# A linear attention stage cut into two unrolled halves around the sparse experts, with the routing in the first and the gathers in the second

## The chip, the cores and the metric

The kernel runs on one core of a Trainium2 chip. The time is that of one execution on the device in microseconds (us), and the figure to forecast is the median of such runs. The engines are called by the names of the profile: PE is TensorE, with PEld its weight loads, DVE is VectorE, ACT is ScalarE, POOL is GpSimd, SP is the engine that issues most transfers. The letter q behind a name is that engine's own instruction queue.

## What is computed

The input x has 4 batches of 512 tokens of 256 features. With xn the layer-normalised x, the output is x + L(xn) + F(xn).

```
L: q = relu(xn Wq), k = relu(xn Wk), v = xn Wv        32 heads of 64
   out = (q (k^T v)) / max(q . sum(k), 1e-6)            per head
   L = out Wo + bo
F: r = xn + causal grouped attention of rmsnorm(xn)     16 query heads, 4 key heads of 128
   h = rmsnorm(r) * ln2
   p = softmax(h gate^T); the 4 largest of p + bias choose the experts, out of 32
   F = r + sum over the 4 of weight * expert(h) + shared(h)
   expert(h) = (silu(h Wg) * (h Wu)) Wd                 256 -> 128 -> 256
```

Everything is float32. The kernel splits each factor of a matrix product into a high and a low part and makes three matmuls of it (`mm3`, lines 108 to 112): ScalarE rounds the high part, VectorE or GpSimd subtracts to get the low one.

## The kernel before

The stages run one behind the other, each as a block that all engines leave together (`Kernel.__init__`, lines 149 to 169): `normalise`, `grouped_attention`, `route`, `shared_expert`, `sparse_experts`, `linear_attention`, `finish`. While the attention runs, SP packs the experts' weights into one array in memory and clears the array of expert rows (lines 905 to 916).

`route` (line 1287) turns the attention's result back to rows, takes its root mean square, scales it, forms the logits in full float32 (line 1506) and finds for each token four experts and four places in the array of expert rows. VectorE does this as one string of operations, each waiting for the one before (`then`, line 1415); a search for one of the four places is four operations (`choose` and lines 1462 to 1464). GpSimd then scatters the rows by 64 indirect transfers, one for each 128 tokens and choice (`scatter`, line 1530): 16 in `route` and 48 in the block of `shared_expert`, whose matmuls are over while the scatters go on.

`sparse_experts` (line 1645) takes tiles of 256 rows of one expert each. The number of steps is fixed (lines 48 to 51): 63 tiles at most, 3 of lag, rounded up to a multiple of 4, which is 68. A step loads 256 rows and one expert's 384 KB of weights and stores 256 rows.

`linear_attention` (line 300) loops over 4 groups of heads (512 columns) and, written out in the loop's body, over 4 batches. For a group and a batch TensorE's order is: kv of the batch before, keys, transposes of the scaled queries of the batch before, two tiles of queries, its m (kv times Wo), keys by rows, two tiles of queries, key sum, and the output product of the batch before (lines 734 to 762). The part that is finished one batch later is done once with zeros at the start and once more behind the loop. VectorE's order is at lines 644 to 664: low halves as they come, then the norms of the four query tiles, which need the key sum, then the output's addition. GpSimd scales each query tile by its norm (line 459) and issues one gather of expert rows behind it (line 462); VectorE adds the gathered rows, weighted, to a row sum that starts at x (lines 570 to 582), and ScalarE stores the sums. The weights of a group are loaded by SP at the start of its iteration into two buffers, rounded by ScalarE (line 491) and subtracted by VectorE (line 586) ahead of the keys that need them; those of values and output follow in the first batch. PSUM has eight banks, taken in turn: a tile's bank is that of the tile eight places earlier, and TensorE waits until that one is read (`Ring.claim`).

Of the kernel before, what the change touches and what calls it, by code (L numbers as in the profile page):

```python
# [18 lines left out]
F32 = mybir.dt.float32  # L19
# [28 lines left out]
MAX_TILES = (T * TOPK - E) // XT + E  # L48
# [65 lines left out]

class Kernel:


    def __init__(self, nc, ins, out):
        self.nc, self.ins, self.out = nc, ins, out
        dram = lambda name, shape, dt: nc.dram_tensor(name, shape, dt).ap()  # L120
        self.xn_rows, self.moe_rows = dram("xn_rows", [T, QD], F32), dram("moe_rows", [P + T, QD], F32)

        self.w_rows = dram("expert_weights", [E, P, EW], F32)

        self.xs, self.ys = dram("expert_rows", [(STEPS + UNROLL) * XT, QD], F32), dram("expert_out", [STEPS * XT, QD], F32)
        with ExitStack() as ctx:
            self.ctx = self.stage_sems = ctx
# [3 lines left out]

            self.x_hi, self.x_lo = self.sem("x_hi"), self.sem("x_lo")
# [9 lines left out]
            self.xT = [sb(ctx, f"xT_{s}", [P, C, T], F32R) for s in ("hi", "lo")]  # L142
            with ExitStack() as near:
# [9 lines left out]
            with ExitStack() as rows:  # L153
                self.xr = [sb(rows, f"xr_{s}", [P, C, T], F32R) for s in ("hi", "lo")]
                self.scattered = self.sem("scattered")
                self.xr_rows = sb(rows, "xr_rows", [P, NT, QD], F32)
                before = nc.snapshot_sems()
# [142 lines left out]
    def linear_attention(self, mem):  # L300
        nc, sb, stage, ps, ins = self.nc, self.sb, self.stage, self.ps, self.ins
        accT, ident = self.accT, self.ident
        W = ("k", "q", "v", "o")
        xT = self.xT
        xn = [sb(mem, f"lin_xn_{s}", [P, NT, QD], F32R) for s in ("hi", "lo")]
        raw = sb(mem, "lin_raw", [P, 2, 1024], F32)
        w = [sb(mem, f"lin_w_{s}", [P, 4, 1024], F32R) for s in ("hi", "lo")]
        k = [sb(mem, f"lin_k_{s}", [P, TB, GRP], F32R) for s in ("hi", "lo")]
# [22 lines left out]
        def wi(name, part, c, a, b):  # L331
            return w[part][:, W.index(name), :].rearrange("p (c n) -> p c n", c=C)[:, c, a:b]
# [1576 lines left out]
```

## Time and profile before

| | us |
|---|---|
| median of 3 runs | 1514.6 |
| lowest and highest | 1512.33, 1516.73 |
| the profiled execution's own time | 1513.03 |
| its span, first to last instruction | 1511.2 |
| TensorE busy in the span | 1294.9 |
| VectorE busy | 1080.1 |
| ScalarE busy | 801.3 |
| GpSimd busy | 669.3 |

The profile is of one execution. Start times in its rows count from the start of the span. A row of the timeline gives the start, the time of the merged instructions, the engine, the line of the kernel, the operation, what it writes and reads, and how many were merged; behind it in brackets the engine's idle time just before, and whose work ended it. "Issue" there is idle time for which the profile shows no other cause. In a table of stretches each engine has its busy time and, in brackets, the number of its instructions; PEclk is the share of the full clock that TensorE was granted.

### The profile page before, as it was taken

To read this page: it belongs to the slowest core of one execution; us is meant where nothing else is said; L and a number is where in the kernel's file an instruction comes from. 1 tells how busy PE (TensorE), PEld (TensorE's weight loads), DVE (VectorE), ACT (ScalarE), POOL (GpSimd) and SP (SyncE) were. 2 spreads that over 40 slices of the span, in tenths; PEclk is the share of its full clock that TensorE was granted. 3 is DMA by queue.
4 is the path that set the end of the run, shared out by engine and by line. 5 is a ranking of instruction groups with operands and counts; after the bars stand their busy time and mean duration, and the time that the engine had idled before them with its cause. 6 is when DMAs were issued, how large, how long until landed. Compare 5 with 4: busy or idle time off the path is not lost. (4 is left out here: it accounts for less than half of the span.)

```text
span 1511.2 us, 25829 instructions
## 1 busy us (share of the span) xinstructions
PE 1294.9 (86%) x7565; PEld 1132.7 (75%) x7565; DVE 1080.1 (71%) x2286; ACT 801.3 (53%) x1843; POOL 669.3 (44%) x734
## 2 busy tenths in 40 slices
PE   3899989997999899972407999969989989998995
PEld 3688868876888688751307999958878878887885
DVE  7688878886888788828306888857766767676765
ACT  3677767766767677743105778733434334333431
POOL 2455545644555456523774555563312322232321
PEclk9999999998999999985758999979999999999998
DMA  5000000000796100000227999952110111101103
GB/s 172 19 15 1 1 25 15 1 2 19 282 331 198 41 1 1 1 4 31 101 101 267 352 337 355 349 181 61 31 57 24 56 40 51 49 25 60 35 17 126
DMA packets 90997, 144.89 MB, mean 96 GB/s; under 512 B 10224, under 2 KB 49680, under 8 KB 90896
## 3 DMA queue, kind: packets, MB, share of 16 engines
q1 hardware_dynamic: 81728, 122.63, 23.8%
q0 software_dynamic: 6720, 18.88, 4.0%
q10 hardware_dynamic: 2448, 2.23, 0.4%
q8 instruction: 39, 0.64, 0.2%
q14 instruction: 62, 0.51, 0.1%
HBM read 92.20 MB, written 64.09 MB: 103 GB/s over the span
## 5 line engine op out<-in xcount | busy, mean ns | idle before, releaser
L942 POOL TENSOR_TENSOR gqa_prob<-gqa_prob,gqa_rinv 128x128 f32<-128x128 f32 (+3 forms) x260 | 213.6, 851 | 215.2 <-DVE gqa_rinv L1134 215.2
L459 POOL TENSOR_TENSOR lin_qn<-lin_q,lin_rn 128x512 f32<-128x512 f32 x64 | 74.9, 1171 | 314.9 <-DVE lin_rn L600 313.7
L995 ACT ACTIVATE gqa_prob<-ps,gqa_nmax 128x128 f32<-128x128 f32 (+3 forms) x260 | 133.5, 526 | 68.1 <-DVE gqa_nmax L1106 68.1
L935 POOL TENSOR_TENSOR gqa_t<-gqa_swap,sinr 128x512 f32<-128x512 f32 x80 | 103.9, 1300 | 73.2 <-ACT gqa_swap L981 72.3
L1106 DVE CUSTOM_DVE_ANT_0 ps<-ps,mask 128x128 f32<-128x128 f32 (+3 forms) x260 | 119.4, 518 | 19.0 <-PE ps L112 18.5
L110 PE MATMUL ps<-lin_w_hi,xT_hi 128*128 128x512 f32 x256 | 106.4, 416 | 17.8 <-DVE lin_w_lo L586 17.7
L110 PE MATMUL ps<-gqa_k_hi,gqa_q_hi 128*128 128x128 f32 (+3 forms) x260 | 91.4, 352 | 23.6 <-DVE gqa_q_lo L1128 14.0
L1144 DVE TENSOR_TENSOR gqa_pT_lo<-ps,gqa_pT_hi 128x512 fp32r<-128x512 f32 (+1 forms) x198 | 105.8, 586 | 0.0
L112 PE MATMUL ps<-lin_w_hi,xT_lo 128*128 128x512 f32 x256 | 102.8, 401 | 0.0
L111 PE MATMUL ps<-lin_w_lo,xT_hi 128*128 128x512 f32 x256 | 102.7, 401 | 0.0
L110 PE MATMUL ps<-gqa_pT_hi,gqa_v_hi 128*128 128x512 f32 (+3 forms) x268 | 86.1, 321 | 10.9 <-DVE gqa_pT_lo L1144 10.9
L1005 ACT ACTIVATE gqa_pT_hi<-ps 128x512 fp32r<-128x512 f32 (+1 forms) x198 | 89.3, 531 | 0.1
L1000 ACT ACTIVATE gqa_q_hi<-gqa_rot 128x512 fp32r<-128x512 f32 x64 | 40.5, 632 | 89.9 <-DVE gqa_rot L1122 89.9
L1745 POOL TENSOR_TENSOR ex_wd_lo<-ex_fetched,ex_wd_hi 128x256 fp32r<-128x256 f32 x68 | 50.0, 736 | 84.9 <-ACT ex_wd_hi L1765 84.9
L112 PE MATMUL ps<-gqa_pT_hi,gqa_v_lo 128*128 128x512 f32 (+3 forms) x268 | 87.5, 327 | 0.0
L111 PE MATMUL ps<-gqa_pT_lo,gqa_v_hi 128*128 128x512 f32 (+3 forms) x268 | 87.4, 326 | 0.0
L111 PE MATMUL ps<-gqa_k_lo,gqa_q_hi 128*128 128x128 f32 (+3 forms) x260 | 87.0, 335 | 0.0
L112 PE MATMUL ps<-gqa_k_hi,gqa_q_lo 128*128 128x128 f32 (+3 forms) x260 | 87.0, 334 | 0.0
L1249 PE MATMUL ps<-ident,gqa_prob 128*128 128x128 f32 x660 | 85.5, 276 | 1.7 <-DVE gqa_t L1087 1.0
L1534 POOL DMA_INDIRECT expert_rows<-xr_rows,slot_i x64 | 65.8, 1029 | 42.2 <-DVE rt_a L1457 20.2
L110 PE MATMUL ps<-ex_x_hi,ex_wgu_hi 128*128 128x256 f32 x272 | 83.2, 306 | 1.3 <-DVE ex_x_lo L1785 1.0
L1761 ACT ACTIVATE ex_wgu_hi<-ex_fetched 128x512 fp32r<-128x512 f32 x68 | 43.0, 632 | 75.2 <-DMA ex_fetched<-expert_weights 74.7
(312 smaller groups left out, 4373.0 us busy)
## 6 DMA issues: line engine op xcount, KB each, us to landing
ex_fetched<-expert_weights SPq DMA_DIRECT2D x71, 384.0 KB, 5.3
expert_rows<-cos_sin SPq DMA_DIRECT2D x36, 512.0 KB, 7.7
ex_rows<-expert_rows SPq DMA_DIRECT2D x72, 256.0 KB, 5.2
expert_out<-ex_y SPq DMA_DIRECT2D x68, 256.0 KB, 5.1
expert_weights<-in_weg SPq DMA_DIRECT2D x32, 128.0 KB, 2.7
expert_weights<-in_weu SPq DMA_DIRECT2D x32, 128.0 KB, 2.7
expert_weights<-in_wed SPq DMA_DIRECT2D x32, 128.0 KB, 2.8
moe_rows<-moe_sum ACTq DMA_DIRECT2D x17, 128.0 KB, 1.7
```

Source lines behind the costliest of these rows:

```text
L110: nc.tensor.matmul(out, lhsT[0], rhs[0], start=start, stop=False)
L111: nc.tensor.matmul(out, lhsT[0], rhs[1], start=False, stop=False)
L112: return nc.tensor.matmul(out, lhsT[1], rhs[0], start=False, stop=stop)
L459: nc.gpsimd.tensor_tensor(qn[:, t, :].rearrange(each, h=GH), q[:, t, :].rearrange(each, h=GH), rn[:, t, :].unsqueeze(2).to_broadcast([P, G ...
L935: nc.gpsimd.tensor_tensor(t2[:, r % 2, :], swap[:, r % 2, :], sinr[:, batch * S:(batch + 1) * S], ALU.mult).then_inc(t2_done.sem, 1)
L942: last = nc.gpsimd.tensor_tensor(at, at, rinv[:, n % 2, i:i + 1].to_broadcast([P, (i + 1) * P]), ALU.mult)
L995: nc.scalar.activation(prob[:, n % 2, off[i]:off[i + 1]], score(n, i), ACT.Exp, bias=nmax[:, n % 2, i:i + 1], scale=-1.0, accum_out=rsum[: ...
L1005: nc.scalar.activation(pT[0][:, TILE_AT[i]:TILE_AT[i] + TILE_W[i]], tile("t", n, i)[:, 0:TILE_W[i]], ACT.Copy).then_inc(pT_hi.sem, 1)
L1106: last = nc.vector.tensor_tensor_reduce(score(n, i), score(n, i), self.mask[:, S - (i + 1) * P:], 1.0, FLOAT_MAX, ALU.add, ALU.min, nmax[: ...
L1144: nc.vector.tensor_tensor(pT[1][:, at], tile("t", n, i)[:, 0:TILE_W[i]], pT[0][:, at].bitcast(F32), ALU.subtract).then_inc(pT_lo.sem, 1)
L1249: last = nc.tensor.transpose(tile("t", n, a)[:, col:col + P], prob[:, n % 2, off[i] + kt * P:off[i] + (kt + 1) * P], ident[:, :])
L1534: self.nc.gpsimd.indirect_dma_start(self.xs, bass.IndirectOffsetOnAxis(ap=self.slot_i[:, n:n + 1], axis=0), self.xr_rows[:, t, :], None).t ...
```

## The change

`linear_attention` is called twice, on either side of the experts, for the groups 0 and 1 and for 2 and 3, and is written out without a loop: 8 units of a group and a batch in each half. What goes on beside it is an object of its own, whose methods are called at named slots of a unit ("S", "T", "A" to "F") in each engine's program. In the first half this is `Routing`, which replaces `route`: its transposes and logits stand in TensorE's units 0 and 1, its steps on VectorE in units 0 to 5, with the string of waiting operations (`then`) kept, and its 64 scatters in GpSimd's units 4 to 7: one behind each of the first three scaled queries, the other 13 behind the fourth. The rows go out to memory in token order first, to the array's first 2048 rows, and come back through four buffers to be scattered. In the second half it is `Gathering`: two gathers behind each scaled query, with eight buffers, and ten additions a unit on VectorE.

The shared expert has no stage any more: its weights are packed as a 33rd expert, and the 2048 rows that lie first in the array are its eight tiles. So there are 71 tiles at most and 76 steps. Its result is one more row to add for each token (the own row).

The weights of the next group's keys and queries are loaded and split in the last unit of the group before (slots "D" and "F"), also across the experts; those of values and output are now split at "D" of a group's first unit, ahead of the copy of the key sum on ScalarE and of the norms on VectorE. The queries are scaled in place. A finished part for zeros is no longer computed. The biases of the linear output are added with the first group's product.

The core of the diff (the bodies of the steps are those of `route`, cut here):

```diff
-MAX_TILES = (T * TOPK - E) // XT + E
+OWN = T // XT
+MAX_TILES = OWN + (T * TOPK - E) // XT + E
+UNITS = NG * B
 LAG = 3
 UNROLL = 4
 STEPS = -(-(MAX_TILES + LAG) // UNROLL) * UNROLL
...
+class Routing:
+
+
+
+    parts = {"rx": 2, "row": 2}
+    CHOSEN, SLOTS, TILES = 13, 39, 43
...
+    def pe(self, slot, u=0):
+        return {
+            (0, "S"): [("rx", 0), ("rx", 1), ("rx", 2), ("rx", 3), ("gw", 0)],
+            (0, "C"): [("r2", 0), ("r2", 1)],
+            (0, "D"): [("lt", 0)],
+            (0, "E"): [("lt", 1), ("lg", 0), ("row", 0)],
+            (0, "F"): [("lg", 1), ("row", 1), ("r2", 2), ("r2", 3)],
+            (1, "A"): [("lt", 2)],
+            (1, "B"): [("lt", 3), ("lg", 2), ("row", 2)],
+            (1, "C"): [("lg", 3), ("row", 3)],
+            (3, "B"): [("rank", 0), ("count", 0)],
+            (4, "D"): [("tn", 0)],
+        }.get((u, slot), [])
...
+    def sync(self, sp, load):
+        nc, ins = self.nc, self.kernel.ins
+        load(0)
+        with nc.allow_non_contiguous_dma(reason="two short vectors"):
...
+        sp.dma_start(self.gate, ins["gate_w"]).then_inc(self.vec_in, 16)
+        load(1)
+        for b in range(B):
+            sp.dma_start(self.places[b], rows[:, TB * b:TB * (b + 1), :]).then_inc(self.xn_in[b], 16)
+        sp.dma_start(self.bias[:, :], ins["bias_e"].partition_broadcast(P)).then_inc(self.vec_in, 16)
+        sp.dma_start(self.tri, ins["tri"]).then_inc(self.vec_in, 16)
+        sp.dma_start(self.tile_number[:, :], ins["tile_number"]).then_inc(self.vec_in, 16)
+        for n in range(2, 6):
+            load(n)
+        kept = self.kernel.xs[0:T].rearrange("(t p) d -> p t d", p=P)
...
+        load(6)
+        load(7)
+        sp.wait_ge(self.step, self.SLOTS)
...
+        def rows_back(t):
+            if t >= TB:
+                sp.wait_ge(self.scattered[t % TB], 16 * TOPK * (t // TB))
+            sp.dma_start(self.rowld[:, t % TB, :], kept[:, t, :]).then_inc(self.row_in[t % TB], 16)
+
+        for t in range(8):
+            rows_back(t)
+        load(8)
+        load(9)
+        for t in range(8, NT):
+            rows_back(t)
...
+        if u >= B:
+            if (u, t) == (B, 0):
+                pool.wait_ge(self.step, self.SLOTS)
+            done = NT * (u - B) + t
+            for n in range(done, done + 1 if t < TB - 1 else NT * (u - B + 1)):
+                if n % TOPK == 0:
+                    pool.wait_ge(self.row_in[n // TOPK % TB], 16 * (n // TOPK // TB + 1))
+                k = self.kernel
+                g.indirect_dma_start(k.xs, bass.IndirectOffsetOnAxis(ap=k.slot_i[:, n:n + 1], axis=0), self.rowld[:, n // TOPK % TB, :], None).then_inc(self.scattered[n // TOPK % TB], 16)
...
+        def place(n):
+            choose(n)
+            then(v.tensor_tensor(a2, a2, row.rearrange("p e t -> p t e"), ALU.mult))
+            then(v.tensor_reduce(k.slot[:, :, n], a2, AX.X, ALU.add))
+            then(v.tensor_copy(k.slot_i[:, :].rearrange("p (t k) -> p t k", k=TOPK)[:, :, n], k.slot[:, :, n]))
+
+        def share(n):
+            choose(n)
+            then(v.tensor_tensor(a2, a2, prob, ALU.mult))
+            then(v.tensor_reduce(k.weight[:, :, n], a2, AX.X, ALU.add))
...
+        elif at == (2, "E"):
+            then(v.tensor_tensor_scan(sel.rearrange(flat), keep.rearrange(flat), a1.rearrange(flat), 0.0, ALU.mult, ALU.add))
...
+        elif at == (3, "E"):
+            place(0)
+            place(1)
+        elif at == (3, "F"):
+            place(2)
+            place(3)
+            assert self.count == self.SLOTS + 1
...
+        elif at == (4, "E"):
+            dve.wait_ge(self.tile_ps, 1)
+            v.tensor_copy(k.tile_expert[:, :], self.tile("tn", 0)[0:1, 0:P]).then_inc(self.table_done, 1)
+            share(0)
+        elif at == (4, "F"):
+            share(1)
+        elif at == (5, "C"):
+            share(2)
+        elif at == (5, "E"):
+            share(3)
...
+        def rows(t):
+            if t >= 2:
+                sp.wait_ge(self.used, self.PER * (t - 1))
+            sp.dma_start(self.x_row[:, t % 2, 0, :], x_tiles[t]).then_inc(self.x_in[t % 2], 16)
+            sp.dma_start(self.x_row[:, t % 2, 1, :], own[t]).then_inc(self.x_in[t % 2], 16)
+
+        load(10)
+        load(11)
+        for t in range(4):
+            rows(t)
...
+    def gather(self, pool, n):
+        if n >= self.SLOTS:
+            pool.wait_ge(self.used, self.PER * ((n - self.SLOTS) // TOPK) + (n - self.SLOTS) % TOPK + 1)
+        k = self.kernel
+        self.nc.gpsimd.indirect_dma_start(self.got[:, n % self.SLOTS, :], None, k.ys, bass.IndirectOffsetOnAxis(ap=k.slot_i[:, n:n + 1], axis=0)).then_inc(self.gathered[n % self.SLOTS], 16)
...
+    def pool(self, pool, u, t):
+        n = 8 * (u - UNITS // 2) + 2 * t + self.AHEAD
+        for i in (n, n + 1):
+            if i < NT * TOPK:
+                self.gather(pool, i)
...
+    def dve(self, dve, u, slot):
+        k = self.kernel
+        if slot == "S":
+            self.nc.vector.tensor_scalar(k.slot_i[:, :], k.slot[:, :, :].rearrange("p t k -> p (t k)"), float(LAG * XT), None, ALU.add).then_inc(self.at_done, 1)
+            return
+        n = 8 * (u - UNITS // 2)
+        for i in {"C": range(n, n + 2), "D": range(n + 2, n + 4), "E": range(n + 4, n + 6), "F": range(n + 6, n + 8)}.get(slot, ()):
+            self.add(dve, i)
...
+            with ExitStack() as near:
+                self.xn = [sb(near, f"lin_xn_{s}", [P, NT, QD], F32R) for s in ("hi", "lo")]
+                self.lin_raw = sb(near, "lin_raw", [P, 2, 1024], F32)
+                self.lin_w = [sb(near, f"lin_w_{s}", [P, 4, 1024], F32R) for s in ("hi", "lo")]
                 with ExitStack() as mem:
-                    self.route(mem)
+                    self.linear_attention(0, mem)
+                nc.clear_and_free_semaphores(nc.allocated_since(before))
+                nc.all_engine_barrier()
                 with ExitStack() as mem:
-                    self.shared_expert(mem)
-            nc.clear_and_free_semaphores(nc.allocated_since(before))
-            nc.all_engine_barrier()
-            with ExitStack() as mem:
-                self.sparse_experts(mem)
-            with ExitStack() as mem:
-                self.linear_attention(mem)
+                    self.sparse_experts(mem)
+                with ExitStack() as mem:
+                    self.linear_attention(1, mem)
...
+    def linear_attention(self, half, mem):
...
+        def program(u):
+
+            late = u > first
+            return ((side.pe("S") if u == first else []) + [("kv", u - 1)] * late + [("k", u)] + side.pe("A", u)
+                    + [("qt", u - 1)] * late + side.pe("B", u) + [("q", u, 0), ("q", u, 1)] + [("m", u - 1)] * late + side.pe("C", u)
+                    + [("xk", u), ("q", u, 2), ("q", u, 3)] + side.pe("D", u) + [("ks", u)] + side.pe("E", u) + [("o", u - 1)] * late + side.pe("F", u))
...
+        def weights_at(u, slot):
+
+            g, b = u // B, u % B
+            return {(0, "S"): [4 * g, 4 * g + 1] if u == 0 else [], (0, "D"): [4 * g + 2, 4 * g + 3], (B - 1, "D"): [4 * g + 4] if g < NG - 1 else [],
+                    (B - 1, "F"): [4 * g + 5] if g < NG - 1 else []}.get((b, slot), [])
...
+                for u in range(first, stop):
                     for t in range(TB):
-                        scale_and_gather(0, b, t)
-                with pool.Fori(1, NG) as g:
-                    for b in range(B):
-                        for t in range(TB):
-                            scale_and_gather(g, b, t)
+                        wait(pool, sig.norm_done, 4 * TB, u, 4 * t + 4)
+                        each = "p (h d) -> p h d"
+                        at = q[:, t, :].rearrange(each, h=GH)
+                        nc.gpsimd.tensor_tensor(at, at, rn[:, t, :].unsqueeze(2).to_broadcast([P, GH, LIN_D]), ALU.mult).then_inc(sig.qn_done, 1)
+                        side.pool(pool, u, t)
+                side.pool_end(pool)
...
+                    for n in weights_at(u, "D"):
+                        weights(n)
+                    side.act(act, u, "D")
+                    wait(act, sig.ks_ps, 1, u, 1)
+                    wait(act, sig.norm_done, 4 * TB, u, 0)
+                    nc.scalar.activation(ksum[:, :], tile("ks", u), ACT.Copy).then_inc(sig.ksum_done, 1)
...
+                    side.dve(dve, u, "D")
+                    wait(dve, sig.ksum_done, 1, u, 1)
+                    for t in range(TB):
+                        norms(u, t)
+                    side.dve(dve, u, "E")
+                    if u > first:
+                        add_out(u - 1)
+                    for n in weights_at(u, "F"):
+                        weights(n)
+                    side.dve(dve, u, "F")
...
+                for a, name in enumerate(("wsg", "wsu")):
+                    dst = self.w_rows[E, :, a * C * I:(a + 1) * C * I].rearrange("p (c i) -> p c i", c=C)
+                    sp.dma_start(dst, ins[name].rearrange("(c p) i -> p c i", p=P)).then_inc(packed, 16)
+                sp.dma_start(self.w_rows[E, :, 2 * C * I:EW], ins["wsd"]).then_inc(packed, 16)
...
```

## Rows read from the trace of the kernel before

**Rows 1.** Busy time by stage; columns: stretch, length, engines, PEclk, DMA share, GB/s
```profile
0.00:659.10 659.10, 590.87 (x3372) 513.96 (x3372) 513.49 (x1275) 439.21 (x1103) 327.70 (x359) 0.97 0.19 65
659.10:802.20 143.10, 42.67 (x189) 29.98 (x189) 59.12 (x112) 32.29 (x71) 81.62 (x90) 0.65 0.19 66
802.20:990.00 187.80, 180.05 (x1496) 177.90 (x1496) 152.69 (x272) 142.31 (x340) 97.48 (x137) 0.98 0.98 342
990.00:1497.20 507.20, 477.60 (x2476) 407.45 (x2477) 349.71 (x619) 187.49 (x329) 162.45 (x149) 0.96 0.16 48
```

**Rows 2.** Timeline, 659 to 803 us: TensorE's first work there, GpSimd's last scatters
```profile
659.16 3.69 PE L1489 MATMUL ps<-ident,accT 128*128 128x128 f32 x32 [1.06 <-PEq L890]
...
789.04 0.97 POOL L1534 DMA_INDIRECT expert_rows<-xr_rows,slot_i  x1 [0.30 <-issue]
790.32 0.97 POOL L1534 DMA_INDIRECT expert_rows<-xr_rows,slot_i  x1 [0.30 <-issue]
```

**Rows 3.** Answers on one line: ns min/median/max, first and last start in us
```profile
L1534 POOL DMA_INDIRECT expert_rows<-xr_rows,slot_i x64: 967/971/1886, 703.5 to 790.3; - x64
...
L1809 PE MATMUL ps<-ident,ex_rows x272: 272/273/472, 802.2 to 981.2; 128*128 128x128 f32 x136
...
L491 ACT ACTIVATE lin_w_hi<-lin_raw x16: 1040/1054/1063, 995.8 to 1380.7; 128x1024 fp32r<-128x1024 f32 x16
...
L586 DVE TENSOR_TENSOR lin_w_lo<-lin_raw,lin_w_hi x16: 1214/1216/2881, 996.9 to 1387.1; 128x1024 fp32r<-128x1024 f32 x16
...
L581 DVE SCALAR_TENSOR_TENSOR moe_sum<-moe_got,moe_weight,moe_sum x48: 443/480/1546, 1033.1 to 1482.5; 128x256 f32<-128x256 f32 x48
```

**Rows 4.** Busy time by unit: an ordinary unit, one that opens a group, the tail
```profile
1051.55:1079.75 28.20, 28.20 (x152) 24.21 (x151) 19.07 (x36) 10.42 (x20) 8.59 (x8) 1.00 0.23 66
1107.93:1144.48 36.55, 30.69 (x152) 25.98 (x151) 24.47 (x41) 14.32 (x24) 6.69 (x6) 0.91 0.20 58
1473.16:1497.20 24.04, 19.07 (x100) 15.95 (x99) 16.32 (x30) 4.94 (x10) 6.72 (x6) 0.93 0.08 23
```

**Rows 5.** Timeline of TensorE at the opening of the second group
```profile
1121.75 0.79 PE L110 MATMUL ps<-lin_w_hi,xT_hi 128*128 128x512 f32 x1 [5.86 <-DVE lin_w_lo L586]
...
1126.60 0.41 PE L112 MATMUL ps<-lin_w_hi,xT_lo 128*128 128x512 f32 x1
...
1128.24 0.39 PE L110 MATMUL ps<-lin_w_hi,xT_hi 128*128 128x512 f32 x1
```

**Rows 6.** Timeline of VectorE in an ordinary unit
```profile
1052.27 0.69 DVE L592 TENSOR_TENSOR lin_qk<-lin_q,lin_ksum 128x512 f32<-128x512 f32 x1 [1.28 <-ACT lin_ksum L552]
...
1060.24 0.20 DVE L600 RECIPROCAL lin_rn<-lin_norm 128x8 f32<-128x8 f32 x1
...
1061.92 0.41 DVE L609 TENSOR_TENSOR lin_kv_lo<-ps,lin_kv_hi 64x256 fp32r<-64x256 f32 x1
```

**Rows 7.** Timeline of GpSimd in the same unit
```profile
1054.26 1.49 POOL L459 TENSOR_TENSOR lin_qn<-lin_q,lin_rn 128x512 f32<-128x512 f32 x1 [16.55 <-DVE lin_rn L600]
...
1061.34 1.05 POOL L459 TENSOR_TENSOR lin_qn<-lin_q,lin_rn 128x512 f32<-128x512 f32 x1
...
1062.55 0.99 POOL L462 DMA_INDIRECT moe_got<-expert_out,moe_at  x1 [0.16 <-issue]
```

**Rows 8.** Timeline of ScalarE in the same unit: key sum copy, last keys copy
```profile
1051.55 0.60 ACT L552 ACTIVATE lin_ksum<-ps 128x512 f32<-128x512 f32 x1
...
1065.09 0.60 ACT L536 ACTIVATE lin_k_hi<-ps 128x512 fp32r<-128x512 f32 x1 [0.76 <-PE ps L112]
```

**Rows 9.** DMA issues of the whole span: count, KB each, median us to landing
```profile
ln<-in_ln_w SPq DMA_DIRECT2D x1, 1.0 KB, 7.4
...
rt_ln<-in_ln_w SPq DMA_DIRECT2D x1, 1.0 KB, 2.3
```

**Rows 10.** Timeline of VectorE in the routing: two slot searches begin
```profile
699.91 0.69 DVE L1457 SCALAR_TENSOR_TENSOR rt_a<-rt_sel,rt_a 128x512 f32<-128x512 f32 x1
...
702.63 0.69 DVE L1457 SCALAR_TENSOR_TENSOR rt_a<-rt_sel,rt_a 128x512 f32<-128x512 f32 x1
```

**Rows 11.** Timeline of TensorE in the routing: the logits of four batches
```profile
672.78 7.05 PE L1506 MATMUL ps<-rt_xr,rt_gw 128*32 128x512 f32 x16
```

More of the change, by code:

```diff
@@ new lines, in linear_attention, with tile, wait, wi @@
+        banks = Banks(tiles, freed)
+        def tile(kind, u, i=0):
+            return ps[:, banks.bank((kind, u, i)), :]
+        side.tile, side.banks = tile, banks
+        def wait(engine, sem, per, u, n):
+            if per * u + n > 0:
+                engine.wait_ge(sem, per * u + n)
+        def wi(n, part, c, a, b):
+            return w[part][:, W.index(n), :].rearrange("p (c n) -> p c n", c=C)[:, c, a:b]
+        def wpair(n, c, a, b):
+            return wi(n, 0, c, a, b), wi(n, 1, c, a, b)
@@ L720, in finish_out @@
+                        last.then_inc(sig.m_ps, 1)
+                def finish_out(u):
+                    wait(pe, sig.m_lo, 2, u, 2)
+                    wait(pe, sig.qs_lo, PAIRS, u, PAIRS)
                     for c in range(C):
[L721 removed]
+                        banks.claim(pe, ("o", u, c))
                         for j in range(PAIRS):
[L723 removed]
@@ new lines, in keys, with queries, rows_by_keys @@
+                def keys(u):
+                    if u % B == 0:
+                        pe.wait_ge(sig.w_lo, u + 1)
+                    for t in range(TB):
+                        project("k", u, t, sig.k_ps)
+                def queries(u, t):
+                    if u % B == 0 and t == 0:
+                        pe.wait_ge(sig.w_lo, u + 2)
+                    project("q", u, t, sig.q_ps)
+                def rows_by_keys(u):
+                    wait(pe, sig.k_lo, TB, u, TB)
+                    if u < B:
+                        side.before_xk(pe, u)
+                    for c in range(C):
+                        banks.claim(pe, ("xk", u, c))
+                        for t in range(TB):
+                            last = mm3(nc, tile("xk", u, c), [x[:, TB * (u % B) + t, c * P:(c + 1) * P] for x in xn], [x[:, t, :] for x in k], t == 0, t == TB - 1)
+                        last.then_inc(sig.xk_ps, 1)
@@ new lines, in key_sum @@
+                def key_sum(u):
+                    wait(pe, sig.xk_lo, C, u, C)
+                    banks.claim(pe, ("ks", u, 0))
+                    for i, part in enumerate(xk):
+                        last = nc.tensor.matmul(tile("ks", u), pick[:, :], part[:, C - 1, :], start=i == 0, stop=i == 1)
+                    last.then_inc(sig.ks_ps, 1)
+                work = {"kv": finish_kv, "qt": finish_q, "m": finish_m, "o": finish_out, "k": keys, "q": queries, "xk": rows_by_keys, "ks": key_sum}
@@ L772, in grouped_attention @@
+                for u in range(first, stop + 1):
+                    for key in program(u) if u < stop else END:
+                        if key[0] in work:
+                            work[key[0]](*key[1:])
+                        else:
+                            side.matmuls(pe, *key)
     def grouped_attention(self, mem):
```

1239 lines of the change are left out of this document (582 added, 657 removed).

## The prediction

> **What bounds the kernel now.** I call one pass over a group of heads and a batch a unit; there are 16, numbered 0 to 15. I first read the busy time by stage [rows 1]. Between 659.1 and 802.2 us (routing, scatters, shared expert) TensorE works 42.67 of 143.1 us and is granted 0.65 of its clock; VectorE works 59.12, GpSimd 81.62. No engine fills this stretch: it is a chain. In the expert stage the DMA share is 0.98 and a step follows the last at the pace of the transfers. In the linear stage TensorE is busy 477.6 of 507.2 us.
>
> Then the ends of that chain: scatters on GpSimd 1.28 us apart, the last issued at 790.32 [rows 2], 64 of them from 703.5 on [rows 3], and 11.9 us after the last the experts' first matmul at 802.2. Then one unit of the linear stage [rows 4]: 28.20 us, all of it TensorE, beside 19.07 of VectorE, 10.42 of ScalarE and 8.59 of GpSimd. A unit that opens a group takes 36.55: TensorE waits 5.86 us for VectorE's low half of the key weights, and then starts a matmul each 0.43 us until 1126.60, against 0.234 (1.64 over 7) after it [rows 5]: the lower clock, 1.2 of 2.4 GHz, for 12 matmuls, 2.3 us. There are three such openings.
>
> **The change part by part.** The sum runs along the profiled execution: span 1511.2, its own time 1513.03, so 1.8 lie outside. That is 1.6 us under the median of the runs.
>
> Removed: the 143.1 us. Everything else is what it costs to do that work elsewhere.
>
> *Expert stage.* The steps go from 68 to 76. The 67 intervals from 802.2 to 981.2 [rows 3] are 2.67 us each, so 8 more cost 21.4; the transfers bind, so nothing covers this. From 802.2 to 990.0 are 187.8; after, 209.2. It contains the shared expert, whose own stage goes. Three more packing transfers in the attention stage lie under a DMA share of 0.19 there [rows 1] and cost nothing; without that cover, three times the 2.3 us of a small one [rows 9].
>
> *First half, unit 0.* TensorE starts with 32 transposes, 3.69 us [rows 2]. Behind them stand the gate's transposes, which wait for six small transfers, and the keys stand behind those. On SP's queue the last of the six is issued after two weight loads and four row loads of 512 KB, 3.1 MB. A 1 KB transfer lands in 2.3 us alone and in 7.4 behind others [rows 9]. At 342 GB/s [rows 1] 3.1 MB take 9.2, and 2.3 more make 11.5; the ends are 3.7 (no wait) and 16 (two such landings behind each other). I take 11.5. Then keys, queries and keys by rows, 24 matmuls each (16.8), the key sum 0.5, the first logits 1.8 (a quarter of 7.05) [rows 11], eight transposes 0.9, cold matmuls 2.3 and a wait of 0.8 for the root's chain: 35 to the key sum.
>
> *Unit 1.* It has no output product yet before its keys (28.2 less 5.6), but three logits (5.4), the row transposes (3.7, 32 as in rows 2), eight more (0.9), small transposes 1.2, and hand-offs with ScalarE, which has to free the banks with ten copies of 0.60 [rows 8]: between 0 and 6, I take the middle, 3, since half of them have other TensorE work ahead of their reader. Together 36.8.
>
> *Units 2 to 7.* TensorE gets little (28.8 in unit 3). What counts is where VectorE's routing steps sit in its program. Today its norms run from 0.7 to 8.9 us after the key sum copy and the low half of kv is taken at 10.4 [rows 6, 8]; TensorE finishes the keys 13.5 after the copy, and needs all four scaled queries then; GpSimd ends the fourth at 10.8 [rows 7]. So the spare time is 2.7. Some steps fit into gaps. In unit 2 four do not, 1.2. After unit 3's norms come four slot searches at 2.72 [rows 10], 10.9 us, and a weight half, 1.22 [rows 3]; the norms themselves start 3 late, as a weight conversion and two rank steps precede them. The low half of kv then comes at 25.5 where the fourth query transpose wants its bank at 15: 10.5 of waiting, 2.3 of cold matmuls, and 1.3 because unit 4's weight shares delay keys by rows. Unit 4 thus takes 42.3. In unit 5 late norms and two more share steps cost 3.9: 32.1. Units 6 and 7 take 28.2. Units 1 to 7 make 225.8.
>
> *Its end.* Scatters go one behind each of three scaled queries, 13 behind the fourth. In unit 7 the fourth query ends 14.9 after the key sum (a weight conversion now precedes it); the last scatter is issued 12 times 1.28 later, 30.3, and 11.9 to the experts' first matmul follow: 42.2. TensorE's own tail of 24.04 [rows 4] is hidden under it. The bursts in units 4 to 6 end 31.5 after a key sum; the next query's norm is ready at 30.9: no loss, but no spare time. First half: 35 + 225.8 + 42.2 = 303.
>
> *Second half.* Key and query weights are ready from unit 7, so the 10 us of clearing and empty products before the first keys go. Unit 8: 16.8 + 0.5, 2.3 cold, 1.4 to start: 21. From here each unit carries eight gathers, two behind each scaled query: 1.06 and twice 1.15 [rows 7], so the fourth query ends at 14.2 instead of 10.8, and TensorE, wanting it at 13.5, waits 0.8: 29.0. VectorE's ten additions a unit (0.48 each [rows 3]) stay in its spare 9 us. The value and output weights now lie ahead of the key sum: two ScalarE halves of 1.05, two VectorE halves of 1.22 and additions start the norms 4.7 late. In unit 13 TensorE waits 5.5 and is cold for 2.3: 36.0. In unit 9 no output product precedes (5.6 less work, wait 11.3): 36.2. In unit 12 one weight is ahead: 34.6. With four units of 29.0 and the tail at 24.9: 21 + 222.8 + 24.9 = 268.7. Of today's three openings, the one between the halves is gone and two are paid in this other form.
>
> The sum: 659.1 + 303 + 209.2 + 268.7 + 14.0 (the finish, 1497.2 to the span's end [rows 1]) = 1454, and 1.8 outside: **1456 us**.
>
> Scatters now run beside a busy VectorE, which the trace of before shows only for gathers: 0.98 to 0.99 [rows 7], against 0.97 for a scatter alone [rows 2]. The Trainium skill, page "SBUF — State Buffer", section "A bandwidth-pool intuition that's wrong", says that a GpSimd-issued DMA that takes about 620 ns alone takes about 3,100 beside a VectorE copy, as it cannot write its descriptors; by that difference, an estimate from that page, 52 scatters in bursts would add some 129 us and the change would lose. The gathers of this trace do not agree, and I take 1.28 apart.
>
> **The rivals.**
> *The slots hold.* VectorE's steps were given slots where it waits today; the waits of units 2, 4, 5, 9, 12 and 13 may be shorter than I make them. For it speaks that VectorE is idle a third of a unit [rows 4]; against it that the slot searches come at once, after the norms. Without any of them the sum is 50 lower; with half of it, 1431.
>
> *The routing is not hidden.* Every hand-off between ScalarE, VectorE and TensorE in units 0 to 5 is paid, as on the chain of today. VectorE's 59.12 of the old stretch [rows 1], less 13 for the shared expert and clearing (an estimate: some 19 operations of the 0.69 of [rows 6]), are 46; I have charged 19 of them. Paying the rest gives about 1485. For it: each step waits for the one before, and the engines' queues are in order.
>
> *Slower: the bursts of scatters.* If a scatter beside VectorE takes p us instead of 1.28, each of four bursts grows by 13 (p - 1.28), and the next scaled queries, TensorE behind them, wait for it. 57 us are lost at p = 2.4; from there on the kernel is slower than before. At 2.6 the time is 1525. The longest scatter today took 1.89 [rows 3], which speaks against it. The lock that the page above describes would be such a mechanism.
>
> **How the numbers follow.** Forecast 0.55 (1456, its own range 1438 to 1474), slots hold 0.22, not hidden 0.15, bursts 0.05; the 0.03 left lies within 0.3% of the time before, about what a measurement of this kernel can tell from no change. The first three are faster. The range reaches to the rivals on both sides, from the likelier half of "the slots hold" to "not hidden": 1424 to 1488.
>
> **What the changed profile would show.** Right: no stretch with TensorE idle between attention and experts; first keys near 671; about 303 us from attention to the experts' first matmul, with one unit near 42 where TensorE waits for VectorE; scatters 1.28 apart and the last some 30 after unit 7's key sum; 76 steps in 209 us; long units 9, 12 and 13, where TensorE waits for GpSimd's scaled queries. Wrong: scatters above 2 us, a first half over 330, units of the second half near 28.2 throughout, or steps of another length than 2.67.

## The result, and the profile after

The changed kernel took 1501.2 us (median of 4 runs, 1496.2 to 1504.9), the kernel before 1515.3 (4 runs). The ratio is 0.990, 95% interval 0.9885 to 0.9919: faster by 14 us where 59 were forecast, and above the range. The profiled execution took 1504.9, with a span of 1502.9; 48.9 us separate it from the sum of 1456. The lengths of units below come from one execution each and vary between executions: with an edit that stands behind the first half (the Silu below), units 1, 2, 4 and 5 take 35.8, 31.9, 45.4 and 35.2, in this execution 37.4, 32.8, 46.1 and 35.6.

The busy time by stage, to set beside [rows 1]: attention, first half, experts, second half, finish.

```profile
0.00:658.70 658.70, 591.06 (x3373) 513.22 (x3374) 513.80 (x1275) 439.98 (x1103) 327.89 (x360) 0.97 0.19 65
658.70:982.20 323.50, 264.50 (x1321) 216.81 (x1322) 221.91 (x370) 114.91 (x221) 117.54 (x121) 0.90 0.20 67
982.20:1212.30 230.10, 207.40 (x1671) 198.78 (x1669) 168.85 (x305) 202.47 (x419) 120.81 (x153) 0.99 0.93 309
1212.30:1487.40 275.10, 245.68 (x1200) 206.04 (x1200) 205.16 (x344) 91.41 (x159) 100.06 (x98) 0.93 0.22 68
1487.40:1502.90 15.50, 3.69 (x32) 3.48 (x32) 5.83 (x9) 0.00 (x0) 0.00 (x0) 0.81 0.80 271
```

Against the forecast: the first half is 20.5 longer (323.5 for 303); from the experts' first matmul to unit 8's key sum copy, at 1233.6, pass 251.4 for 209.2 and 21, 21.2 more; from there to unit 15's copy 227.2 for 222.8; tail and finish 3.1 more. The third row has the largest sign: ScalarE, which worked 142.31 of 187.80 us there before, now works 202.47 of 230.10, and the DMA share has come down from 0.98 to 0.93. That the transfers no longer bind is a guess here; the first experiment tests it.

**What ScalarE does there.** ACT_TABLE_LOAD is an instruction of its own, which loads the table for a function such as Exp or Silu. In the kernel before, the last one ahead of the experts stands in the shared expert, and the loop has none:

```profile
732.58 1.28 ACT L1581 ACT_TABLE_LOAD   x1
```

In the changed kernel, ScalarE's groups of instructions by form, those of the experts' loop that load a table:

```profile
L1863 ACT ACT_TABLE_LOAD x19 | 24.4, 1283 | 24.9 <-POOL ex_fetched L1841 24.6
L1871 ACT ACT_TABLE_LOAD x19 | 24.4, 1283 | 0.3
```

And its timeline around the start of one pass of four steps:

```profile
1004.81 0.38 ACT L1871 ACTIVATE ex_silu<-ps 128x256 f32<-128x256 f32 x1 [0.22 <-PE ps L114]
1005.21 1.28 ACT L1863 ACT_TABLE_LOAD   x1
1006.51 0.63 ACT L1863 ACTIVATE ex_wgu_hi<-ex_fetched 128x512 fp32r<-128x512 f32 x1
...
1008.25 1.28 ACT L1871 ACT_TABLE_LOAD   x1
1009.55 0.39 ACT L1871 ACTIVATE ex_silu<-ps 128x256 f32<-128x256 f32 x1
```

Two loads a pass, 19 passes, 38 times 1.283 us: 48.8 us that the kernel before did not have in this stage at all. The first product of each step, from its first start to its last:

```profile
L112 PE MATMUL ps<-ex_x_hi,ex_wgu_hi x304: 277/283/562, 982.2 to 1205.5; 128*128 128x256 f32 x152
```

75 intervals in 223.3 us: a step is 2.98 us, not the 2.67 of [rows 3].

**What VectorE and GpSimd do in a unit.** VectorE and then GpSimd in unit 7, beside [rows 6, 7]:

```profile
909.84 0.69 DVE L1060 TENSOR_TENSOR lin_qk<-lin_q,lin_ksum 128x512 f32<-128x512 f32 x1 [2.52 <-ACT lin_ksum L1037]
...
911.50 0.20 DVE L1068 RECIPROCAL lin_rn<-lin_norm 128x8 f32<-128x8 f32 x1
911.80 1.57 DVE L1060 TENSOR_TENSOR lin_qk<-lin_q,lin_ksum 128x512 f32<-128x512 f32 x1
...
914.64 1.57 DVE L1060 TENSOR_TENSOR lin_qk<-lin_q,lin_ksum 128x512 f32<-128x512 f32 x1
...
920.02 0.20 DVE L1068 RECIPROCAL lin_rn<-lin_norm 128x8 f32<-128x8 f32 x1
```

```profile
911.78 1.04 POOL L959 TENSOR_TENSOR lin_q<-lin_q,lin_rn 128x512 f32<-128x512 f32 x1 [3.29 <-DVE lin_rn L1068]
912.98 1.27 POOL L293 DMA_INDIRECT expert_rows<-rt_area,slot_i  x1 [0.16 <-issue]
914.63 1.03 POOL L959 TENSOR_TENSOR lin_q<-lin_q,lin_rn 128x512 f32<-128x512 f32 x1 [0.37 <-DVE lin_rn L1068]
```

And VectorE in the kernel before, where the first scaling of the unit starts at 1054.26 and takes 1.49 [rows 7]:

```profile
1053.92 0.20 DVE L600 RECIPROCAL lin_rn<-lin_norm 128x8 f32<-128x8 f32 x1
1054.16 0.69 DVE L592 TENSOR_TENSOR lin_qk<-lin_q,lin_ksum 128x512 f32<-128x512 f32 x1
```

Both engines wait for the same reciprocal. Before, VectorE's product for the next tile started first and took 0.69. Now the scaling starts 0.02 earlier, takes 1.04, and the product takes 1.57: in the first half three times a unit 0.88 us, in the second mostly once. The four norms of unit 7 last 10.4 us, from the first product's start to the last reciprocal's end, for 8.2 in [rows 6]; that is less than 2.6 more, as two of the maxima before the reciprocals took 0.49 there and take 0.17 here. The Trainium skill, page "SBUF — State Buffer", section "Who interferes with whom", says that a VectorE instruction with two SBUF inputs contends with a GpSimd instruction that reads SBUF, and that the order of issue decides which of the two blocks. The rows agree, in both orders.

**The steps as promised.** Units 3, 4 and 14 by busy time, and then TensorE's waits in unit 4:

```profile
767.40:797.80 30.40, 30.30 (x158) 25.39 (x157) 23.08 (x39) 13.20 (x25) 4.98 (x4) 1.00 0.00 1
797.80:843.90 46.10, 33.39 (x156) 27.62 (x155) 39.06 (x63) 13.67 (x24) 4.51 (x4) 0.81 0.12 40
1400.10:1430.40 30.30, 28.82 (x151) 24.06 (x150) 24.30 (x42) 10.48 (x20) 12.26 (x12) 1.00 0.21 61
```

```profile
PE ps L1157 <- DVE lin_kv_lo L1074: 6.0, 1, 6.0
PE ps L1157 <- DVE accT L1091: 4.7, 1, 4.7
PE ps L1157 <- POOL lin_q L959: 2.0, 1, 2.0
```

Unit 4 is the long one. TensorE waits 10.7 us there for what stands behind the slot searches in VectorE's program (the output's addition and the low half of kv), for 10.5 forecast, and 2.0 for a scaled query, which comes ahead of the searches and is late with the norms. The scatters' row shows that they are not slowed:

```profile
L293 POOL DMA_INDIRECT expert_rows<-rt_area,slot_i x64: 956/961/1880, 848.5 to 967.4; - x64
```

### The profile page after: what moved, and what is told of

Its sections match the earlier page's. It is cut to its first block and busy times, and to the rows that moved or that the text cites. A ratio compares the mean times of both kernels' runs of the same rounds, so it can differ in the third digit from the quotient of the medians.

```text
span 1502.9 us, 25273 instructions
## 1 busy us (share of the span) xinstructions
PE 1312.3 (87%) x7593; PEld 1138.3 (76%) x7593; DVE 1115.6 (74%) x2302; ACT 848.8 (56%) x1900; POOL 666.3 (44%) x730
## 5 line engine op out<-in xcount | busy, mean ns | idle before, releaser
L959 POOL TENSOR_TENSOR lin_q<-lin_q,lin_rn 128x512 f32<-128x512 f32 x64 | 69.0, 1079 | 313.5 <-DVE lin_rn L1068 313.1
L1847 POOL TENSOR_TENSOR ex_wd_lo<-ex_fetched,ex_wd_hi 128x256 fp32r<-128x256 f32 x76 | 67.9, 893 | 105.2 <-ACT ex_wd_hi L1867 105.2
L112 PE MATMUL ps<-ex_x_hi,ex_wgu_hi 128*128 128x256 f32 x304 | 93.4, 307 | 17.2 <-DVE ex_x_lo L1887 17.2
L113 PE MATMUL ps<-lin_w_lo,xT_hi 128*128 128x512 f32 x256 | 105.8, 413 | 0.0
L1060 DVE TENSOR_TENSOR lin_qk<-lin_q,lin_ksum 128x512 f32<-128x512 f32 x64 | 73.2, 1144 | 18.0 <-ACT lin_ksum L1037 12.9
L114 PE MATMUL ps<-ex_x_hi,ex_wgu_lo 128*128 128x256 f32 x304 | 86.4, 284 | 0.0
```

The lines of the kernel that those rows point to most:

```text
L112: nc.tensor.matmul(out, lhsT[0], rhs[0], start=start, stop=False)
L113: nc.tensor.matmul(out, lhsT[0], rhs[1], start=False, stop=False)
L114: return nc.tensor.matmul(out, lhsT[1], rhs[0], start=False, stop=stop)
L959: nc.gpsimd.tensor_tensor(at, at, rn[:, t, :].unsqueeze(2).to_broadcast([P, GH, LIN_D]), ALU.mult).then_inc(sig.qn_done, 1)
L1060: nc.vector.tensor_tensor(qk[:, :], q[:, t, :], ksum[:, :], ALU.mult).then_inc(sig.norm_done, 1)
```

## The experiments

Each starts from the changed kernel unless said otherwise; the time of the kernel before is measured beside it and lay between 1514.3 and 1515.9. "Now" is the changed kernel's profile.

**One Silu ahead of the experts' loop.**

```diff
                 act.wait_ge(cleared_last, 1)
+                nc.scalar.activation(warm[:, :], ident[:, 0:1], ACT.Silu)
                 with act.Fori(0, STEPS // U) as it:
```

> The changed kernel with one edit: ScalarE computes one Silu of a 128x1 column ahead of the experts' loop. Theory (tables): the loop is entered with another function table on ScalarE than the one it ends a pass with, so the program loads a table at the head of each pass of four steps and another before its first Silu, 38 loads of 1.283 us in the stage, 48.8 us of ScalarE; these make a step 2.95 us instead of 2.67. With the Silu ahead they go: no table load inside the loop, ScalarE's busy time in the stage 48 us less, a step back to about 2.67, the stage from 223.8 to about 203, the kernel at about 1479. Rival (the step is longer for another reason, GpSimd's low half of the down weights at 0.90 us instead of 0.74, or the eight tiles of the shared expert): the loads go, but the step stays above 2.85 and the kernel above 1495.

1478.5 us, ratio 0.977 (0.974 to 0.980). The first products, and the stage by busy time:

```profile
L112 PE MATMUL ps<-ex_x_hi,ex_wgu_hi x304: 277/283/562, 978.9 to 1181.2; 128*128 128x256 f32 x152
```

```profile
978.90:1187.90 209.00, 200.58 (x1670) 197.79 (x1668) 170.63 (x304) 159.17 (x382) 108.85 (x152) 0.99 0.98 340
```

The loop has no load any more, a step is 2.70, the DMA share is back at 0.98, and the stage takes the 209 us of the forecast. 22.7 us are won by one instruction on a column; the rival falls.

**The reverse, in the kernel before.** The same line with `ACT.Exp`.

> The kernel before with one edit: ScalarE computes one Exp of a 128x1 column ahead of the experts' loop, so that the loop is entered with another table than Silu's. Theory (the table at the loop's entry decides): two loads in each of the 17 passes, 34 of 1.283 us, ScalarE becomes the bound, the step goes from 2.67 to about 2.95, the kernel from 1515 to about 1534. Rival (the loads hide under the transfers, the longer step of the changed kernel has another cause): 1520 or less.

1536.1 us, 21.8 more, ratio 1.0136 (1.012 to 1.015). The loads in its loop, and its first products:

```profile
L1763 ACT ACT_TABLE_LOAD x17 | 21.8, 1283 | 0.3
L1771 ACT ACT_TABLE_LOAD x17 | 21.8, 1283 | 0.3
```

```profile
L110 PE MATMUL ps<-ex_x_hi,ex_wgu_hi x272: 277/283/563, 804.4 to 1005.7; 128*128 128x256 f32 x136
```

A step of 3.00 with 68 steps and the old shared stage. So neither the 33rd expert nor the eight steps make a step longer; the function that ScalarE used last before the loop does, by the table that it leaves.

**The product no longer waits for the reciprocal.**

```diff
-                    wait(dve, sig.norm_done, 4 * TB, u, 4 * t)
+                    wait(dve, sig.norm_done, 4 * TB, u, 4 * t - 2 if t else 0)
```

> The changed kernel with one edit: the product of query and key sum of the next 128 tokens no longer waits for the reciprocal of the last ones, only for the sum that reads its buffer. Theory (who comes first): in the changed kernel GpSimd's scaling starts 0.02 us before VectorE's product, and the product takes 1.57 us instead of 0.69, three times a unit; with the edit VectorE starts first, its product is back at 0.69 and GpSimd's scaling at about 1.5 instead of 1.04. The fourth norm is ready 2.6 us sooner in units 0 to 7; the waits for the low half of kv in units 2, 4 and 5 (1.7, 6.0 and 2.3) shrink by up to 2.6 each; the second half, paced by GpSimd, stays. 1492 to 1496. Rival (it does not matter which of the two waits): GpSimd loses what VectorE wins, all units within 0.5 us, 1499 to 1503.

1489.5 us, 11.7 less, ratio 0.983 (0.981 to 0.985). VectorE and GpSimd in unit 7:

```profile
897.28 0.20 DVE L1068 RECIPROCAL lin_rn<-lin_norm 128x8 f32<-128x8 f32 x1
897.40 0.65 DVE L1060 TENSOR_TENSOR lin_qk<-lin_q,lin_ksum 128x512 f32<-128x512 f32 x1
```

```profile
897.57 1.38 POOL L959 TENSOR_TENSOR lin_q<-lin_q,lin_rn 128x512 f32<-128x512 f32 x1 [3.41 <-DVE lin_rn L1068]
```

Units 2 and 4 to 6 come to 28.6, 42.8, 33.0 and 28.2 (now 32.8, 46.1, 35.6, 29.8), against 29.4, 42.3, 32.1 and 28.2 in the forecast. The second half stays: 30.1 to 30.8 in the ordinary units. The rival falls: it matters which of the two waits. But the waits that shrink are not all the expected ones. In unit 2 TensorE's wait for the low half of kv goes (1.7), as the theory has it; in units 4 and 5 that wait stays (6.1 and 2.3, now 6.0 and 2.3), and what goes there is 2.0 for a scaled query, 1.1 of 4.7 for the output's addition and 1.7 for the table of tiles.

**Why the order had turned round.** Two guesses. First, GpSimd's scaling had lost a wait that was always met:

```diff
                         wait(pool, sig.norm_done, 4 * TB, u, 4 * t + 4)
+                        wait(pool, sig.qt_ps, PAIRS, u, 0)
```

> The changed kernel with one wait more: GpSimd's scaling, behind its wait for the norm, also waits for the transposes of the unit before, as the kernel before has it there; by then they have long been done, so the wait is always met. Theory (a race between two engines that start on the same reciprocal): in the kernel before the scaling started 0.14 us behind the reciprocal's end and the product 0.04; in the changed one 0.08 and 0.10, as the second wait has gone with the scaling in place. With the wait back the scaling starts some 0.06 later, VectorE's product comes first, takes 0.69 again in units 1 to 7, and the kernel is faster by the wait: 1489 to 1493. Rival (the product's own later start decides, or the one wait is too short): the products stay at 1.57 and the kernel at 1499 to 1503.

1502.0 us, ratio 0.991 (0.989 to 0.994): the same as without. VectorE, then GpSimd, in unit 7:

```profile
906.80 0.20 DVE L1069 RECIPROCAL lin_rn<-lin_norm 128x8 f32<-128x8 f32 x1
907.11 1.57 DVE L1061 TENSOR_TENSOR lin_qk<-lin_q,lin_ksum 128x512 f32<-128x512 f32 x1
```

```profile
907.09 1.04 POOL L960 TENSOR_TENSOR lin_q<-lin_q,lin_rn 128x512 f32<-128x512 f32 x1 [3.26 <-DVE lin_rn L1069]
```

The guess was wrong. The second: in the kernel before, the product carries one wait (the reciprocal), as the other (the queries' copy) stands on an instruction of the loop ahead of it; written out, the product carries both. That is how the program is read here; the trace does not show where a wait stands.

```diff
-                    wait(dve, sig.q_done, TB, u, t + 1)
+                    if t == 0:
+                        wait(dve, sig.q_done, TB, u, TB)
```

> The changed kernel with one edit: VectorE waits for all four queries' copies at the first product of a unit, so that each later product has one wait, the one for the reciprocal, as in the kernel before, where the other stood on an instruction of its own ahead of it. Theory (two waits on one product cost it the race): in the changed kernel the product starts 0.10 us behind the reciprocal's end, in the kernel before 0.04; with one wait it is back at 0.04, ahead of GpSimd's scaling at 0.08; the products take 0.69, the scalings about 1.5, as in the run where the product did not wait for the reciprocal: 1488 to 1493. Rival (the number of waits does not matter, the product's later start has another cause): products at 1.57, 1497 to 1503.

1491.4 us, ratio 0.985 (0.983 to 0.987). The same two engines:

```profile
897.01 0.20 DVE L1069 RECIPROCAL lin_rn<-lin_norm 128x8 f32<-128x8 f32 x1
897.25 0.69 DVE L1061 TENSOR_TENSOR lin_qk<-lin_q,lin_ksum 128x512 f32<-128x512 f32 x1
```

```profile
897.30 1.54 POOL L959 TENSOR_TENSOR lin_q<-lin_q,lin_rn 128x512 f32<-128x512 f32 x1 [3.26 <-DVE lin_rn L1069]
```

Without the wait for the queries' copy the product starts 0.04 behind the reciprocal's end, with it 0.10. That wait is the cause: 0.06 us in a start decide some 10 us of the kernel. That any second wait costs as much is not shown, and two rows speak against it. The reciprocal has a second wait by the program from unit 1 on, and starts 0.03 to 0.04 behind the maximum there as in unit 0; and GpSimd's scaling, with the wait added above, started 0.09 behind the reciprocal's end, for 0.08. In these two the wait that is met last is written first, in the product second; whether that makes the difference was not tried.

**Gathers behind the fourth query.**

```diff
-        n = 8 * (u - UNITS // 2) + 2 * t + self.AHEAD
-        for i in (n, n + 1):
+        n = 8 * (u - UNITS // 2) + t + self.AHEAD
+        for i in range(n, n + 1 if t < TB - 1 else n + 5):
```

> The changed kernel with one edit: of the eight gathers of a unit one goes behind each of the first three scaled queries and five behind the fourth, instead of two behind each. Theory (GpSimd's gathers pace the second half): the fourth scaled query, now 14.3 us behind the key sum, comes at about 11.4; ordinary units of the second half go from 30.4 to 28.8, units 9, 12, 13 and the tail lose about 3 each: 1501 to about 1484. Rival (VectorE's norms are the pace, which the waits for the low half of kv would show): units at 29.9, 1497 or more.

1496.1 us, 5.1 less, ratio 0.987 (0.984 to 0.989); units 10, 14 and 15 take 30.0 instead of 30.3, unit 9 31.1 instead of 33.8. This is close to the rival, and TensorE's waits in unit 14 say why: first in the run with the early product alone, then in this one.

```profile
PE ps L1157 <- POOL lin_q L959: 1.4, 1, 1.4
```

```profile
PE ps L1157 <- DVE lin_kv_lo L1074: 1.2, 1, 1.2
```

Take GpSimd's limit away and VectorE's stands there, and the other way round. So the two together:

> The changed kernel with two edits, the product that no longer waits for the reciprocal and five of eight gathers behind the fourth query. Alone they won 11.7 and 5. Theory (in the second half VectorE's norms and GpSimd's gathers are two limits of nearly the same height, so that removing one shows the other: with the first alone TensorE waits 1.4 a unit for GpSimd's query, with the second alone 1.2 for VectorE's low half of kv): together more than the sum, ordinary units of the second half from 30.4 to about 28.7, 1474 to 1478. Rival (they add up): 1484 or more, units of the second half at 29.8 or more.

1474.3 us, ratio 0.972 (0.969 to 0.975): 26.9 less, where the parts had won 11.7 and 5.1. Units 10, 14 and 15 are at 28.3, where the kernel before had 28.2 [rows 4]. They do not add up: each limit hid the other.

**The gate's transposes behind the keys.** `("gw", 0)` moves from unit 0's slot "S" to its "A", ScalarE's copy with it.

> The changed kernel with one edit: the gate's two transposes stand behind unit 0's keys in TensorE's program instead of ahead of them, and ScalarE's copy of them moves with them. Theory (the keys of unit 0 wait only for the small transfers): the first keys start at about 665 instead of 672.8, when their weights are ready, and everything behind is 7 us earlier: about 1494. Rival (the wait moves on): VectorE's splitting of the rows (to 672.2) and ScalarE's squares (to 670.3) stand ahead of the keys' copies and the root's chain behind them, so that unit 0 gains 3 us or less: 1498 or more.

1498.2 us, ratio 0.989 (0.987 to 0.991), 3 less, with an interval that overlaps that of the changed kernel. TensorE in unit 0:

```profile
665.93 0.50 PE L112 MATMUL ps<-lin_w_hi,xT_hi 128*128 128x512 f32 x1 [2.51 <-DVE lin_w_lo L1055]
...
673.57 0.30 PE L525 MATMUL ps<-ident,rt_area 32*128 32x32 f32 x2 [1.89 <-DMA rt_tile_number<-in_tile_number]
...
681.82 1.97 PE L531 MATMUL ps<-ident,rt_r 128*128 128x128 f32 x8 [4.96 <-DVE rt_r L760]
```

From TensorE's first transposes to the keys pass 6.2 us instead of 14.2, but 6.9 are waited behind them, for the last small transfer and for the root's chain, where 1.3 were before; unit 0 is 2.4 shorter. The rival holds: the wait moves on.

**The value and output weights earlier.** `weights_at(u, "D")` becomes "C" for the group's first unit, ahead of the rows by keys, on ScalarE and VectorE.

> The changed kernel with one edit: the value and output weights of a group are converted at the place before the rows by keys (after the last unit's m), not between them and the norms. Theory (they stand ahead of the norms, and the norms' end is what TensorE waits for): in units 4, 8 and 12 the norms start sooner, TensorE's waits in units 1, 5, 9, 13 shrink by 3 to 4 each and the wait for a value weight at unit 9 (2.44) goes: 1501 to about 1488. Rival (VectorE is full there as well): the low half of the rows by keys, and so the key sum, comes later by what the norms win; units 0, 4, 8, 12 grow, 1499 or more.

1486.6 us, ratio 0.982 (0.980 to 0.984): 14.6 less. Units 4, 5, 9, 12 and 13 come to 43.7, 34.0, 31.6, 34.1 and 30.3 (now 46.1, 35.6, 33.8, 37.2, 33.9), and none grows.

**All five edits.**

> All five edits together: Silu ahead of the loop, product early, gathers last, gate behind the keys, weights early. If what each costs lies at its own place (experts 22.7, norms and gathers 24, weights 10, gate 3), 1501 less 60: about 1441, a ratio of 0.951 to before. If the waits hide under one another: 1455 or more.

1432.5 us, ratio 0.945 (0.944 to 0.947): 69 less than the changed kernel, more than the sum of 60 expected. Two more edits, each alone on this one and then both: the slot searches in unit 4's places instead of behind unit 3's norms, and 17, 17, 17 and 13 scatters in units 4 to 7.

> The kernel with five edits (1432.5), and one more: the four slot searches go from behind unit 3's norms into unit 4's places before its norms (one, one, two), and what stood there (table of tiles, norming, shares) into units 5 to 7. Theory (the searches stand ahead of the low half of kv, for which TensorE waits in unit 4): unit 4 goes from 40.3 to about 31, nothing else grows by more than 1: about 1424. Rival (VectorE is the bound of unit 4 wherever they stand): the low half of the queries or the rows by keys comes late instead, unit 4 stays over 36, 1429 or more.

1428.9 us, ratio 0.943 (0.941 to 0.946). Unit 4 goes from 40.3 to 36.0, half of what was expected; TensorE's longest wait in the first half is now another, for the key sum's input:

```profile
PE ps L1220 <- DVE lin_xk_lo L1127: 6.1, 1, 6.1
```

The searches delay the low half of the rows by keys, and with it the key sum. Both theories have a part.

> The kernel with five edits (1432.5), and one more: 17 scatters in each of units 4 to 6 and 13 in unit 7, instead of 16 in each. Theory (the last scatter sets when the experts start): three scatters fewer behind unit 7's key sum, 3.8 us less from it to the experts' first matmul (42.4 there now): about 1429. Rival (the longer bursts run into the next unit's queries, which wait for GpSimd): units 5 to 7 grow by what the end wins, 1432 or more.

1429.2 us, ratio 0.943 (0.941 to 0.945). From unit 7's key sum to the experts' first matmul pass 38.5 us instead of 42.4, and units 5 to 7 stay within 0.1: the theory holds. In the second half unit 12 is 1.3 longer and unit 9 2.0 shorter, as in the run with the later searches; why stays open.

> Both of these edits on the kernel with five. If they are independent: 9 and 3.8 less than 1432.5, about 1420, a ratio of 0.937 to before. If the searches in unit 4 make the first scatters late, or the bursts the queries: 1427 or more.

1426.4 us, ratio 0.942 (0.940 to 0.944); the intervals of the last three overlap, so that the gain of the pair over either is not shown. Each also overlaps that of the five edits; what the units show is the firmer evidence for these two edits.

## Why the prediction was wrong

*Removed: the 143.1 us.* Right in that the stage is gone. But its list of signs wanted no stretch with TensorE idle between attention and experts, and there is one, as its own sum had it: the half's end takes 43.8 for 42.2, and from 962.0 on TensorE works 2.04 of 20.2 us, while GpSimd issues the last scatters and clears the experts' buffers.

*Expert stage.* This is the first step that failed: the intervals "are 2.67 us each, so 8 more cost 21.4; the transfers bind, so nothing covers this". The count of 76 was right, the length not. I read the DMA share of 0.98 as a property of the loop and priced the shared expert's stage as work that only leaves. It also left ScalarE with Silu's table at the loop's door: in the trace of before the shared expert's Silu loads the table at 732.58, once, and the loop none. Put linear units with the router's Exp in front, and the loop enters with another table than it ends with; the program then loads on every pass. 75 intervals times 0.31 are 23 us, the two edits with Silu and Exp gave 22.7 and 21.8 with opposite sign. None of the rivals put a cost on ScalarE in the experts' stage; of the prediction's signs of being wrong, "steps of another length than 2.67" is the one that came.

*Norms.* The second: "its norms run from 0.7 to 8.9 us after the key sum copy", taken from the unit of before as if unrolling left it alone. They run 2.2 longer, 10.4 us for 8.2. With the early product units 2 to 7 and the end come to 28.6, 29.8, 42.8, 33.0, 28.2, 29.2 and 42.3 against 29.4, 28.8, 42.3, 32.1, 28.2, 28.2 and 42.2: with norms of about the length assumed (7.1 to 8.3) the units come within 1.0 of the forecast. The waits behind them are those named, if not to the size: in unit 4, 9.7 for 10.5, part of it for the output's addition. The first half is then 308.6 for 303, of which unit 0 has the larger part.

*Unit 0.* 38.4 for 35: TensorE waited 10.2 behind the 3.7 of its transposes, until 13.9, where the forecast took 11.5 between 3.7 and 16.

*Second half.* The forecast 29.0 of an ordinary unit, from the fourth scaled query at 14.2, was measured 30.3 with that query at 14.3; TensorE waits 0.8 for it, as forecast; behind it the low half of kv was late as well (0.6), as the norms end 11.1 us after the key sum's copy for 8.9. These two make 1.4 of the 2.1 above [rows 4]; where the rest lies stays open. Units 9 and 13 came shorter (33.8 and 33.9 for 36.2 and 36.0), unit 12 longer (37.2 for 34.6); the wait named, for GpSimd's scaled queries, is there in all three (4.7, 5.0 and 3.8). "Slots hold" did not happen by itself: its six units take 219.4 for 210.6. With all five edits they take 189.5.

*Rivals.* "The routing is not hidden" has the nearest time, 1485, but by another mechanism: unit 1, where most hand-offs are, takes 37.4 for 36.8. The bursts of scatters: median 0.961, 1.27 apart and less, far from the 2.4 that would decide. The Trainium skill, page "SBUF — State Buffer", section "A bandwidth-pool intuition that's wrong", has 3,100 ns for a GpSimd-issued transfer beside a VectorE copy. No scatter came near it: the longest of the 64 took 1.88 us, and the median is within 0.01 of that before. What VectorE ran beside them were mostly products, sums and reductions, so the case of the Trainium skill, a copy, is not tested.

## What to carry to other kernels

Before a stage is moved, ask what state it leaves behind for the next: on ScalarE the loaded table is part of a loop's entry, and a single small activation of the loop's last function ahead of it costs one load instead of two a pass. A share of 0.98 on one resource says what binds now; the next bound's distance belongs in the range: here ScalarE worked 0.76 of the step, and two loads a pass would fill the rest. Where two engines start on one signal and slow each other, give the one on the path the head start, and after a rewrite read the durations of both again.

## What the runs showed of the hardware

A table load takes 1.283 us, and the instruction behind it starts 0.02 after its end, the load itself 0.02 after the instruction before it. The Trainium skill, page "ScalarE: Activation LUTs", section "What ACT_TABLE_LOAD costs", gives the same 1283 ns and about 1,380 of drain on top, 2.66 us together; the rows show no such drain, and the measurement decides. Two loads, 2.57 us, cost a pass of four steps 1.2 us here (11.91 for 10.69 before); ScalarE had some 2.6 of idle time in a pass, in which the rest can lie.

VectorE's product, with the wait for the queries' copy on it, started 0.06 us later than without, and that decided which engine was stopped: VectorE for 0.88, or GpSimd for 0.50 (1.54 for 1.04). Small instructions take longer as well: VectorE's 128x8 maximum, 0.17 elsewhere in the unit, took 1.70 in unit 14 of the changed kernel and ended 0.05 after the scaling that ran beside it; that the scaling is the reason is not shown.
